# Attention in three passes: who rounds the probabilities, who takes the low halves, who empties PSUM

### What does this kernel compute?

```python
def attention(hidden, ctx, wq, wk, wv, wo, ln_w):      # 16 x 112 x 1024, 16 x 375 x 1024
    x = rmsnorm(hidden, ln_w)
    q = (x @ wq.T)      # 32 heads of 32
    k = (ctx @ wk.T)    # 8 heads of 32, each used by 4 query heads
    v = (ctx @ wv.T)
    attn = softmax(q @ k.T / sqrt(32))
    return (attn @ v) @ wo.T
x = x + attention(layernorm(x), ctx_4096, ...)
x = x + ffn(layernorm(x), ...)   # sign weights, 8 routed channel scales
```

### What was edited?

- Probabilities are rounded to their high half by ScalarE (`round_p`), right after the exponential, instead of by VectorE (`split_p`).
- The context's low halves (`split_ctx`) are taken by GpSimd instead of by VectorE. The low halves of the probabilities stay on GpSimd; in the last batch VectorE still takes two thirds of them (`last_p_lo`).
- The outputs of `pv` are copied out of PSUM by VectorE (`take_o`) instead of by ScalarE.
- The row maxima were negated and split by VectorE (`negate`), turned by TensorE as 32 rows (`max_turn`) and copied from PSUM (`take_turned`). Now they are turned first, as 16 rows, and negated and split while they are read from PSUM, into two tiles instead of one.

```diff
 max_turn (PE)
-                    pe.wait_ge(neg_ready, 2 * b + h + 1)
-                    pe.transpose(bank[0:32, 0:Q], neg_max[:, h, :], ident[0:Q, 0:Q]).then_inc(t_mm, 1)
+                    pe.wait_ge(a_max, 16 * b + 8 * h + 8)
+                    pe.transpose(bank[0:16, 0:Q], row_max[:, h, :], ident[0:Q, 0:Q]).then_inc(t_mm, 1)
...
 VectorE
-                def negate(s, b, h):
-
-                    dve.wait_ge(a_max, 16 * b + 8 * h + 8)
-                    if s is None or s > 0:
-                        dve.wait_ge(t_mm, 2 * b + h - 1)
-                    dve.tensor_scalar(neg_max[:, h, 0:16].bitcast(F32R), row_max[:, h, :], -1.0, None, ALU.mult).then_inc(neg_step, 1)
-                    dve.wait_ge(neg_step, 2 * b + h + 1)
-                    dve.scalar_tensor_tensor(out=neg_max[:, h, 16:32], in0=row_max[:, h, :], scalar=-1.0,
-                                             in1=neg_max[:, h, 0:16], op0=ALU.mult, op1=ALU.subtract).then_inc(neg_ready, 1)
-
                 def take_turned(s, b, h, bank):
+
                     dve.wait_ge(t_mm, 2 * b + h + 1)
                     if s is None or s > 0:
                         dve.wait_ge(shift_in[h], NSD * b)
-                    dve.tensor_copy(max_t[h][:], bank[0:32, 0:Q]).then_inc(t_ready, 1)
-
-                def split_p(s, b, g):
-                    dve.wait_ge(exp_ready, NG * b + g + 1)
-                    if s is None or s > 0 or g >= 2:
-                        dve.wait_ge(pv_mm, NG * b + g - 1)
-                    dve.tensor_copy(p_hi[g % 2][:], p_f[g % 2][:]).then_inc(p_hi_ready, 1)
...
+                    dve.tensor_scalar(shift_hi[h][:], bank[0:16, 0:Q], -1.0, None, ALU.mult).then_inc(t_hi_ready, 1)
+                    dve.wait_ge(t_hi_ready, 2 * b + h + 1)
+                    dve.scalar_tensor_tensor(out=shift_lo[h][:], in0=bank[0:16, 0:Q], scalar=-1.0,
+                                             in1=f(shift_hi[h][:]), op0=ALU.mult, op1=ALU.subtract).then_inc(t_ready, 1)
+
+                def take_o(s, b, g):
+                    dve.wait_ge(pv_mm, NG * b + g + 1)
+                    if s is None or s > 0 or g >= OB:
+                        dve.wait_ge(o_out[g % OB], 16 * (NG // OB * b + g // OB))
+                    dve.tensor_copy(o_sb[g % OB][:], o_ps[0:VW, 0:REP * Q]).then_inc(o_ready, 1)
...
-                        for q, k in lo_splits(s, g) if g != 2 else []:
-                            split_ctx(n + k, (par + k) % 2, q)
-                        if on(s, 0):
-                            split_p(s, n, g)
+                        if g >= 2 and on(s, 0):
+                            take_o(s, n, g - 2)
+                        if g < 2 and on(s, -1):
+                            take_o(ahead(-1), n - 1, NG - 2 + g)
...
 GpSimd
+                def split_ctx(b, par, h):
+                    pool.wait_ge(c_hi_ready, 4 * b + h + 1)
+                    cs = slice(2 * h, 2 * h + 2)
+                    pool.tensor_tensor(c_lo[par][:, cs, :], c_raw[:, cs, :], f(c_hi[par][:, cs, :]), ALU.subtract).then_inc(c_lo_ready, 1)
+
                 def emit(s, n, par, j):
                     for g in range(NG):
+                        for q, k in lo_splits(s, g):
+                            split_ctx(n + k, (par + k) % 2, q)
...
 ScalarE
-                def take_o(s, b, g):
-                    act.wait_ge(pv_mm, NG * b + g + 1)
...
+                def round_p(s, b, g):
+
+                    act.wait_ge(exp_ready, NG * b + g + 1)
+                    if s is None or s > 0 or g >= 2:
+                        act.wait_ge(pv_mm, NG * b + g - 1)
+                    act.copy(p_hi[g % 2][:], p_f[g % 2][:]).then_inc(p_hi_ready, 1)
```

More of the change, by code:

```diff
@@ L387, in phase_attention @@
         row_max = sb("a_row_max", [Q, 2, 16])
-        neg_max = sb("a_neg_max", [Q, 2, 32])
-        max_t = [sb(f"a_max_t{i}", [32, Q], F32R) for i in range(2)]
+        shift_hi = [sb(f"a_shift_hi{i}", [16, Q], F32R) for i in range(2)]
+        shift_lo = [sb(f"a_shift_lo{i}", [16, Q], F32R) for i in range(2)]
         a_ps = ps("a_ps", [P, 2, 512])
@@ L406, in phase_attention @@
         a_max = sem("a_a_max")
-        neg_step = sem("a_neg_step")
-        neg_ready = sem("a_neg_ready")
+        t_hi_ready = sem("a_t_hi_ready")
         t_mm = sem("a_t_mm")
@@ L520, in shift @@
                 def shift(par, h):
-                    for hl in range(2):
+                    for hl, tile in enumerate((shift_hi, shift_lo)):
                         dst = f(q_st[par][96 + hl:97 + hl, 4 * h:4 * h + 4, :]).rearrange("p g (r t) -> p (g r) t", t=Q)
-                        sp.dma_start(dst, f(max_t[h][16 * hl:16 * hl + 16, :])).then_inc(shift_in[h], 16)
+                        sp.dma_start(dst, f(tile[h][:])).then_inc(shift_in[h], 16)
                 def store_o(b, g):
@@ L736, in take_turned, with last_p_lo @@
                         dve.wait_ge(shift_in[h], NSD * b)
-                    dve.tensor_copy(max_t[h][:], bank[0:32, 0:Q]).then_inc(t_ready, 1)
-                def split_p(s, b, g):
-                    dve.wait_ge(exp_ready, NG * b + g + 1)
-                    if s is None or s > 0 or g >= 2:
-                        dve.wait_ge(pv_mm, NG * b + g - 1)
-                    dve.tensor_copy(p_hi[g % 2][:], p_f[g % 2][:]).then_inc(p_hi_ready, 1)
[L744 to L749, removed]
+                    dve.tensor_scalar(shift_hi[h][:], bank[0:16, 0:Q], -1.0, None, ALU.mult).then_inc(t_hi_ready, 1)
[7 more added lines that the diff above has]
+                    dve.tensor_copy(o_sb[g % OB][:], o_ps[0:VW, 0:REP * Q]).then_inc(o_ready, 1)
+                def last_p_lo(b, g):
+                    dve.wait_ge(p_hi_ready, NG * b + g + 1)
+                    if g == 0:
+                        dve.wait_ge(p_lo_ready, NG * b)
+                    dve.tensor_tensor(p_lo[g % 2][:, 0:2, :], p_f[g % 2][:, 0:2, :], f(p_hi[g % 2][:, 0:2, :]),
+                                      ALU.subtract).then_inc(p_lo_ready, 1)
                 def split_v(s, n, par, job):
@@ L763, in split_k @@
                                       ALU.subtract).then_inc(k_lo_ready, 1)
[L765 to L768, removed]
                 def emit(s, n, par, j):
+                    ahead = lambda k: None if s is None else s + k
                     for g in range(NG):
@@ L773, in emit @@
                             split_k(n + 1, k_bank(1 - par, 1), 1)
-                        if g == 2:
-                            for q, k in lo_splits(s, g):
-                                split_ctx(n + k, (par + k) % 2, q)
                         if on(s, 1):
-                            row_maxima(None if s is None else s + 1, n + 1, g, 0)
+                            row_maxima(ahead(1), n + 1, g, 0)
                         if g == 0 and on(s, 1) and s != -1:
@@ L783, in emit @@
                         if g == 6 and on(s, 1):
-                            take_turned(None if s is None else s + 1, n + 1, 0, ring[par])
+                            take_turned(ahead(1), n + 1, 0, ring[par])
                         if s == B - 2 and g >= NG - DEN_PARTS:
@@ L789, in emit @@
                             dve.reciprocal(part, part).then_inc(den_rec, 1)
+                        if g >= 2 and on(s, 0):
+                            take_o(s, n, g - 2)
+                        if g < 2 and on(s, -1):
+                            take_o(ahead(-1), n - 1, NG - 2 + g)
                         if g == 5:
                             split_v(s, n, par, 1)
-                        for q, k in lo_splits(s, g) if g != 2 else []:
-                            split_ctx(n + k, (par + k) % 2, q)
-                        if on(s, 0):
-                            split_p(s, n, g)
+                        if s == B - 1:
+                            last_p_lo(n, g)
                         if on(s, 1):
[L797 to L801, removed]
+                            row_maxima(ahead(1), n + 1, g, 1)
                         if g == 1:
@@ L809, in _ @@
                 schedule(dve, emit)
+                take_o(B - 1, B - 1, NG - 2)
+                take_o(B - 1, B - 1, NG - 1)
             @block.gpsimd
@@ L814, in _ @@
                     pool.memset(f(k_st[i][96:98, :, :]), 1.0).then_inc(ones_ready, 1)
+                pool.wait_ge(ones_ready, 4)
+                def split_ctx(b, par, h):
+                    pool.wait_ge(c_hi_ready, 4 * b + h + 1)
+                    cs = slice(2 * h, 2 * h + 2)
+                    pool.tensor_tensor(c_lo[par][:, cs, :], c_raw[:, cs, :], f(c_hi[par][:, cs, :]), ALU.subtract).then_inc(c_lo_ready, 1)
                 def emit(s, n, par, j):
                     for g in range(NG):
+                        for q, k in lo_splits(s, g):
+                            split_ctx(n + k, (par + k) % 2, q)
                         if s == B - 1:
@@ L836, in exponentials @@
                     act.activation(p_f[g % 2][:], b_ps[0:KCS, :, 0:REP * Q], ACT.Exp, scale=SCALE).then_inc(exp_ready, 1)
```

(10 more changed lines are left out.)

### What does the profiler show before the change?

One profiled execution on the slowest core, in us unless ns is written; L12 is line 12 of the kernel. 1 busy time (PEld: TensorE's weight loads), 2 busy tenths in 40 slices (PEclk: granted clock), 3 DMA queues, 4 the chain that ended last, 5 costly groups with the idle time before them and its releaser, 6 DMA issues. The chain is left out here.

```text
span 1249.0 us, 18761 instructions
## 1 busy us (share of the span) xinstructions
PE 1135.2 (91%) x6232; PEld 972.9 (78%) x6232; DVE 810.0 (65%) x1081; ACT 457.1 (37%) x610; POOL 556.9 (45%) x259
## 2 busy tenths in 40 slices
PE   3999998889999999999999999998659999999996
PEld 2999997778887788788887888886447888888874
DVE  6554421677878887788778877878755555555542
ACT  5221110144534454444444454445532222222220
POOL 5111001056665555656665665566432435344331
PEclk9999998799999999999999999999788999999998
DMA  7556434544345444544454444334793433424100
GB/s 236 165 130 173 109 91 134 156 123 127 98 123 146 123 102 116 148 119 106 131 138 120 105 134 128 91 90 160 176 266 93 141 110 115 136 84 140 44 35 34
DMA packets 156929, 156.06 MB, mean 125 GB/s; under 512 B 86560, under 2 KB 142112, under 8 KB 154832
## 3 DMA queue, kind: packets, MB, share of 16 engines
q1 hardware_dynamic: 152816, 140.75, 41.7%
q0 software_dynamic: 4064, 14.68, 3.5%
HBM read 99.03 MB, written 37.39 MB: 109 GB/s over the span
## 5 line engine op out<-in xcount | busy, mean ns | idle before, releaser
L720 DVE TENSOR_REDUCE a_row_max<-a_ps 112x2 f32<-112x750 f32 x248 | 232.2, 936 | 118.9 <-PE a_ps L584 117.4
L824 POOL TENSOR_TENSOR p_buf<-a_p_f,p_buf 125x1344 fp32r<-125x1344 f32 x60 | 184.9, 3081 | 183.8 <-DVE p_buf L743 183.8
L836 ACT ACTIVATE a_p_f<-b_ps 125x1344 f32<-125x1344 f32 x128 | 165.6, 1294 | 204.7 <-PE b_ps L597 201.0
L824 POOL TENSOR_TENSOR a_p_lo<-a_p_f,p_buf 125x1344 fp32r<-125x1344 f32 x60 | 184.9, 3082 | 96.8 <-DVE p_buf L743 96.8
L584 PE MATMUL a_ps<-a_k_st,a_q_st 96*112 96x376 f32 x496 | 134.0, 352 | 40.6 <-DVE a_row_max L720 39.6
L611 PE MATMUL o_ps<-p_buf,a_v_st 125*66 125x448 f32 x384 | 142.3, 370 | 4.5 <-POOL p_buf L820 2.6
L584 PEld LDWEIGHTS a_ps<-a_k_st,a_q_st 96*112 96x112 f32 x496 | 79.4, 178 | 64.5 <-DVE a_row_max L720 57.6
L743 DVE CAST p_buf<-a_p_f 125x1344 fp32r<-125x1344 f32 x128 | 114.7, 896 | 10.4 <-PE o_ps L612 10.0
L1068 PE MATMUL o_w_ps<-o_wo_hi,o_a_hi 128*128 128x512 f32 x224 | 92.4, 412 | 14.5 <-DVE o_a_lo L1357 8.0
L597 PE MATMUL b_ps<-a_q_st,a_k_st 98*125 98x448 f32 x384 | 104.1, 380 | 0.2 <-ACT a_p_f L836 0.2
L1140 PE MATMUL o_f_ps<-o_sign,o_xs_hi 128*128 128x512 f32 x224 | 93.2, 416 | 3.2 <-DVE o_xs_lo L1293 3.2
(11 more groups left out here) (165 smaller groups left out, 2711.3 us busy)
## 6 DMA issues: line engine op xcount, KB each, us to landing
spare<-in_ctx_t SPq DMA_DIRECT2D x16, 1504.0 KB, 6.8
a_q_st<-q_scratch SPq DMA_DIRECT2D x96, 224.0 KB, 3.7
o_scratch<-a_o_sb SPq DMA_DIRECT2D x128, 115.5 KB
q_scratch<-p_buf SPq DMA_DIRECT2D x256, 56.0 KB, 1.7
a_k_st<-a_k_hi SPq DMA_DIRECT2D x256, 47.0 KB, 2.3
spare<-o_scratch SPq DMA_DIRECT2D x84, 128.0 KB, 3.3
q_x_in<-in_x POOLq DMA_DIRECT2D x16, 448.0 KB, 4.4
spare<-r_scratch SPq DMA_DIRECT2D x56, 128.0 KB, 3.5
```

The lines of the kernel that those rows point to most:

```text
L720: dve.tensor_reduce(row_max[:, g // 4, (g % 4) * 4 + 2 * p:(g % 4) * 4 + 2 * p + 2], row_banks(s, p)[0:Q, 0:2, 0:K], AX, ALU.max).then_inc ...
L824: pool.tensor_tensor(p_lo[g % 2][:], p_f[g % 2][:], f(p_hi[g % 2][:]), ALU.subtract).then_inc(p_lo_ready, 1)
L836: act.activation(p_f[g % 2][:], b_ps[0:KCS, :, 0:REP * Q], ACT.Exp, scale=SCALE).then_inc(exp_ready, 1)
```

### What were the times without the change?

| | |
|---|---|
| time, median of 3 runs | 1250.51 us |
| span of the profiled execution, first to last instruction | 1249.0 us |
| mean granted TensorE clock | 0.964 |
| TensorE matmul busy | 1135.2 us (91%) |
| TensorE weight load busy | 972.9 us (78%) |
| VectorE busy | 810.0 us (65%) |
| ScalarE busy | 457.1 us (37%) |
| GpSimd busy | 556.9 us (45%) |

### Faster or slower?

The edit saved 4.7% of the run time.

The changed kernel takes 1193.12 us (median of 4 runs, 1190.62 to 1193.9), the kernel before 1250.49 us in the same comparison: ratio 0.9533, 95% interval 0.9518 to 0.9548. It is 57.4 us faster.

What follows compares the result with a forecast made beforehand. TensorE was taken to set the pace, waiting only for VectorE's row maxima; 35 to 49 us of waits, less 8 us for GpSimd and 4 us for the last batch, left about 31 us: 1219 us, 1201 to 1238 in 8 of 10 cases.

Steps and rivals of the forecast that it cites:

- the reason why VectorE was late: Attention phase, overlapped stretch: VectorE works in order through rounding (854 ns) and context splits (1524 ns), so row maxima come late.
- the 12 us that were taken off the sum: Deductions from the 35 to 49 us gain: 8 us for leftover waits on GpSimd, 4 us for the last batch.
- TensorE sets the pace and waits only for row maxima: Overlapped attention stretch: TensorE's only listed waits are for VectorE's row maxima, 2.4 to 3.4 us per batch.
- all the waits would go: Attention phase: with eight roundings (6.8 us) and four splits (6.1 us) per batch off VectorE, row maxima come in time.
- 35 to 49 us are to be had: Overlapped attention batches: some 14.5 batches, each with 2.4 to 3.4 us of TensorE waits for row maxima to save.
- 8 us be taken off for leftover waits on GpSimd: Groups that hold a context split: GpSimd is nearly full in these four groups per batch; 8 us off the gain.
- 4 us be taken off for the last batch: Last batch: nothing hides ScalarE's longer chain there; 4 us off the gain.
- The costs of what moved: Moved work: rounding 1.4 us on ScalarE, a split 1.7 to 2.0 us on GpSimd, eight output copies 4.5 us on VectorE.
- The way to the other side: Four split groups per batch: GpSimd's chain takes 6.4 us against 5.1, about 1322 us; slower by over 0.3%: 0.07.

### Why was the prediction right in its direction and too small?

The prediction was 1219 us (1201 to 1238), some 31 us faster; measured were 1193.12 us, 57.4 us faster. Two steps failed: the reason why VectorE was late, and the 12 us that were taken off the sum.

The main cause: in the kernel before, VectorE's operations that read and write only SBUF (the negation of the maxima, the low halves of the context) were held by GpSimd's subtract of 3.08 us, and as VectorE works in order, the row maxima behind them came late and TensorE waited. With nothing changed but GpSimd's subtracts cut to 16 of 448 columns in all batches but the last, the kernel before took 1194.37 us against 1251.3 us: the whole gain, with VectorE's list untouched. The negation then took 175 ns instead of 1584 ns, the context split 926 ns instead of 1524 ns. One operation of 16 elements per group, from SBUF to SBUF, put into the changed kernel took it from 1193 to 1320.8 us; the same operation reading PSUM left it at 1193.6 us. The change takes from VectorE all three kinds of operation that were held or would be: negation, context split, rounding.

- That TensorE sets the pace and waits only for row maxima: right. These waits fell from 58.3 to 7.3 us at the weight loads (from 39.8 to 3.9 us at the matmuls), where the kernel gained 57.4 us.
- That VectorE was late because it works in order through rounding (854 ns) and context splits (1524 ns): this step failed. The order is right, the lengths are not the operations' own. A split alone takes 0.93 us, the 1524 ns were a mean over free and held ones, and the negation of 16 elements, with a mean of 1584 ns in the same stretch, was given no price. Rounding was not held before (842 to 864 ns between 300 and 830 us); with only rounding moved to ScalarE and the PSUM copies to VectorE the kernel took 1237.05 us. That all the waits would go was right by luck: the work that left VectorE was also all the work that was held.
- That 35 to 49 us are to be had, if all waits for row maxima go: the size was a little low. The higher end, from the waits at the weight loads (3.4 us per batch), was the better one: up to the last row maximum 53.1 us were gained. The clock was not in the sum. The kernel before fell to 0.97 in four of ten stretches of 50 us between 300 and 800 us, a mean of 0.988; over some 600 us that is up to 7 us, by this estimate. The changed kernel ran at 1.00. How the 53.1 us divide is open: 51.0 us of waits and 7 us of clock are 5 us too many. A wait at the weight loads also counts time in which a matmul still ran (one of 2.31 us left the matmuls idle for 2.00 us), and at the matmuls the waits fell by only 35.9 us.
- That 8 us be taken off for leftover waits on GpSimd: this failed too. GpSimd is busy for 417 of 500 us, but between 400 and 700 us TensorE never waits for it.
- That 4 us be taken off for the last batch, where nothing hides ScalarE's longer chain: this failed, in its sign. From the last row maximum to the last output copy it took 29.8 us before (857.4 to 887.2) and 25.8 us after (804.3 to 830.1). At the start of it a negation took 2.27 us in the kernel before, behind GpSimd's subtract. Without these two terms the sum would have ended between 1201 and 1215 us, its best end still 8 us short of the measured time: 4 us of that are this shorter end, the rest the waits and the clock above.
- The costs of what moved were right: rounding 1.32 us on ScalarE (1.4 estimated), a split 1.82 us on GpSimd (1.7 to 2.0), eight copies 4.9 us on VectorE (4.5).
- The way to the other side, in which GpSimd lines up behind ScalarE in the groups with a split and TensorE waits, did not come: between 400 and 700 us GpSimd waited 45 us for roundings, and TensorE for none of it.

The parts do not add up. Turning the maxima first gained 2 us alone, the swap (rounding to ScalarE, PSUM copies to VectorE) 15 us alone, the change without the swap 34 us, all together 57 us. With the context splits on GpSimd and rounding still on VectorE, a rounding takes 1536 ns instead of 855, so the split's move pays in full only when rounding leaves too. That the clock makes up the rest (1.00 with the swap alone, 0.96 with the turn alone, 0.99 before) fits roughly in size; it was read from the records and not tested by itself.

The Trainium skill, "SBUF — State Buffer", section "Who interferes with whom", says that a VectorE instruction in a 2-port mode, or with two SBUF inputs, and a GpSimd instruction that reads SBUF exclude each other: whoever comes first keeps the shared pair of ports for its whole instruction. By that section a reduction like the row maxima, which read PSUM, is never held. This case's traces agree: row maxima took 911 to 942 ns throughout, before and after, while the negation and the split ended 0.04 and 0.81 us behind GpSimd's subtract. One operation does not fit the order of coming: the longest hold, told at the end, lasted past a subtract of GpSimd that began 1.40 us after it.

### What carries over to other kernels?

A mean that is far above the length of the same operation elsewhere in the trace, or 1.3 us for 16 elements where another took 0.17 us, can be a wait that the profile counts as busy: lay the timelines of VectorE and GpSimd over each other before adding up loads. What stands ahead of a critical operation in VectorE's list is better read from PSUM or moved to ScalarE while GpSimd runs long SBUF operations. Move all operations that can be held: in this case the ones that were left took longer (the rounding 1536 ns instead of 855, the negation 1834 ns instead of 1584).

### What did the runs show of the hardware that was not expected?

- The hold goes both ways: with rounding on VectorE and context splits on GpSimd, splits took up to 2.44 us instead of 1.82 us, and the roundings up to 2.62 us instead of 0.86 us. ScalarE's rounding of the same tile, with GpSimd as busy, stayed at 1.315 to 1.327 us.
- An operation of 16 elements was held for up to 4.45 us, longer than one subtract of 3.1 us; it began at 720.43 us, in a context split of GpSimd (720.05 to 721.87), and ended at 724.88, 0.02 us behind the subtract that followed.
- The clock: a wait of the same length was not always followed by the same clock. Of thirteen waits of 2.3 us at the weight loads between 300 and 800 us, four were followed by a lower granted clock in the kernel before, and twelve with the maxima turned first alone (down to 0.50 from 512 to 514 us, behind a wait that ended at 510.22). With the swap alone the thirteen waits at the same place in the list took 1.7 to 1.8 us, and the clock stayed at 1.00 from 300 to 800 us. What makes the difference was not tried.
